# Last token steps reordered on all engines, POOL's weights of tile 9 ahead of its numbers, end counts read early

## The diff under test

On all engines the order of steps 11 to 14 is another. In step 11 VectorE takes tile 11's first normalising before tile 9's statistics, and tile 8's one-hot rows move to step 12; GpSimd takes `rs_h` of tile 11 first, then `rs_a` of tile 10, and last the weights of tile 8. Tile 9's one-hot rows move from step 12 to 13, and its weights on GpSimd from step 12 to behind `rs_a` of tile 11 in step 13. ScalarE squares tile 10 in step 11, and in step 13 copies `xfT` of tile 11 before the exponentials of tile 10; `xf` of tile 11 is written in step 14. TensorE does the logits of tile 11 before the table of tile 9. At the end, GpSimd reads both counts before it waits on either.

```diff
@@ POOL
             def step(s):
-                rstd(s + -2, a_links, ...)
+                if not final(s + -1):
+                    rstd_a(s + -2)
                 rstd_x(s + 2)
+                if not draining(s) or s.off == TILES:
+                    move_numbers(s + -4)
                 if not draining(s):
-                    move_numbers(s + -4)
                     invert_weights(s + -3)
+                if s.off == TILES + 1 and draining(s):
+                    invert_weights(s + -4)
+                    weigh_rows(s + -4)
                 rstd(s, t_links, ...)
                 if has(s + -2):
                     wait(pool, exp_done, (s + -2).n - 1)
-                rstd(s + -2, o_links, ...)
-                if not draining(s):
+                if final(s):
+                    rstd_h(s)
+                    rstd_a(s + -1)
+                    rstd_o(s + -2)
                     weigh_rows(s + -3)
-                rstd(s, h_links, ...)
-                if draining(s):
+                else:
+                    rstd_o(s + -2)
+                    if not draining(s):
+                        weigh_rows(s + -3)
+                    rstd_h(s)
+                if draining(s) and s.off > TILES:
                     move_numbers(s + -4)
                     invert_weights(s + -3)
                     weigh_rows(s + -3)
...
+            blocks = [pool.value_load(over_list[0:1, E + RING + 2 + u:E + RING + 3 + u], ...) for u in range(2)]
             for u in range(2):
-                odd_even = pool.value_load(over_list[0:1, E + RING + 2 + u:E + RING + 3 + u], ...)
-                pool.wait_ge(scattered[u], (odd_even + E // 2) * 16)
+                pool.wait_ge(scattered[u], (blocks[u] + E // 2) * 16)
@@ ACT, drain
-                if s.off == TILES:
-                    square(s + -2)
-                if s.off == TILES + 1:
-                    number_tokens(s + -4)
                 norm_h(s + -1)
                 copy_T(s + -1, xn_transposed, ...)
-                exp(s + -3)
-                add_hx(s + -1)
-                if s.off != TILES + 1:
+                if s.off == TILES:
+                    norm_o(s + -3)
+                    exp(s + -3)
+                    add_hx(s + -1)
                     number_tokens(s + -4)
+                    square(s + -1)
+                copy_T(s + -2, xf_transposed, ...)
                 if s.off == TILES:
                     norm_o(s + -2)
-                    square(s + -1)
-                copy_T(s + -2, xf_transposed, ...)
-                if s.off != TILES:
-                    norm_o(s + -2)
+                else:
+                    exp(s + -3)
+                    if s.off == TILES + 2:
+                        norm_o(s + -3)
+                    number_tokens(s + -4)
@@ ACT, step
+                if final(s):
+                    square(s + -1)
                 copy_T(s + -2, xf_transposed, ...)
...
-                norm_o(s + -2)
+                if not final(s):
+                    norm_o(s + -2)
@@ DVE, drain
-                if norm_o:
+                if s.off == TILES:
+                    route.maximum()
                     norm_o.scale()
                     norm_o.add()
-                if s.off <= TILES + 1:
-                    route.maximum()
+                    before_last = Slots(s + -4)
+                    before_last.hot_low()
+                    before_last.hot_high()
                     route.scale_maximum()
+                    low_xn(s + -1)
                     norm_o.stats()
                     norm_o.aggregate()
                     rank(route)
-                low_xn(s + -1)
-                if s.off == TILES:
                     route.weights()
-                    place_slots(slots)
+                    slots.read()
+                    slots.high()
+                    slots.low()
                 if s.off == TILES + 1:
+                    norm_o.scale()
+                    norm_o.add()
+                    norm_o.stats()
+                    route.maximum()
+                    norm_o.aggregate()
+                    route.scale_maximum()
+                    before_last = Slots(s + -4)
+                    before_last.hot_low()
+                    before_last.hot_high()
+                    rank(route)
                     route.weights()
                     slots.read()
                 if s.off == TILES + 2:
                     route.maximum()
                     route.scale_maximum()
-                    place_slots(Slots(s + -4), False)
-                    rank(route)
+                    before_last = Slots(s + -4)
+                    before_last.high()
+                    before_last.low()
+                    before_last.hot_low()
+                    route.invert()
+                    route.bias()
+                    before_last.hot_high()
+                    route.best()
+                    route.strike()
+                    route.choose()
                     route.weights()
+                    slots.read()
                     place_slots(slots)
+            def last_step(s, norm_h, norm_o, slots):
+                norm_h.stats()
+                norm_h.aggregate()
+                low_xn(s + -1)
+                norm_h.centre()
+                norm_h.scale()
+                norm_h.stats_of_h()
+                slots.read()
+                norm_h.aggregate_h()
+                norm_o.stats()
+                slots.high()
+                norm_o.aggregate()
+                slots.low()
@@ PE, step
-                logits(s + -3)
+                if s.off != TILES + 2 or not draining(s):
+                    logits(s + -3)
...
                     mix(s + -1)
+                    transpose_d(s + -2, h2_ready, h2, p_xfT, ...)
                     if s.off == TILES:
                         positions(s + -3)
                         table(s + -4)
-                    transpose_d(s + -2, h2_ready, h2, p_xfT, ...)
-                    if s.off > TILES:
-                        if s.off == TILES + 2:
-                            positions(s + -4)
+                    if s.off == TILES + 1:
+                        logits(s + -2)
                         table(s + -4)
-                        if s.off == TILES + 2:
-                            pe.wait_ge(pos_read, (s + -3).n)
-                            positions(s + -3)
+                    if s.off == TILES + 2:
+                        positions(s + -4)
+                        table(s + -4)
+                        pe.wait_ge(pos_read, (s + -3).n)
+                        positions(s + -3)
+                    if s.off > TILES + 2:
+                        table(s + -4)
```

More of the change, by code:

```diff
@@ L595, in weigh_rows, with rstd_a, rstd_o, rstd_h @@
                 pool.tensor_scalar(xf[t.slot(2)][0:R, D:ROW], wsel[0:R, 0:E], wfac[0:R, :], SCALE, ALU.mult, ALU.mult).then_inc(wts_ready, 1)
+            def rstd_a(t):
+                rstd(t, a_links, sq_done, mean_sq, 1.1920928955078125e-07, ve_a, rs_a, rs_a_ready)
+            def rstd_o(t):
+                rstd(t, o_links, var_o_ready, mv_o[:, 1:2], 1e-5, ve_o, rs_o[t.slot(2)], rs_o_ready, mv_o[:, 0:1], nm_o, xf_ready)
+            def rstd_h(t):
+                rstd(t, h_links, var_h_ready, mv_h[:, 1:2], 1e-5, ve_h, rs_h, rs_h_ready, mv_h[:, 0:1], nm_h, hx_ready, rs1_h)
             def rstd_x(t):
@@ L600, in step @@
             def step(s):
-                rstd(s + -2, a_links, sq_done, mean_sq, 1.1920928955078125e-07, ve_a, rs_a, rs_a_ready)
+                if not final(s + -1):
+                    rstd_a(s + -2)
                 rstd_x(s + 2)
+                if not draining(s) or s.off == TILES:
+                    move_numbers(s + -4)
                 if not draining(s):
-                    move_numbers(s + -4)
                     invert_weights(s + -3)
+                if s.off == TILES + 1 and draining(s):
+                    invert_weights(s + -4)
+                    weigh_rows(s + -4)
                 rstd(s, t_links, var_t_ready, mv_t[:, 1:2], 1e-6, ve_t, rs_t, rs_t_ready)
@@ L608, in step @@
                     wait(pool, exp_done, (s + -2).n - 1)
-                rstd(s + -2, o_links, var_o_ready, mv_o[:, 1:2], 1e-5, ve_o, rs_o[s.slot(2)], rs_o_ready, mv_o[:, 0:1], nm_o, xf_ready)
-                if not draining(s):
+                if final(s):
+                    rstd_h(s)
+                    rstd_a(s + -1)
+                    rstd_o(s + -2)
                     weigh_rows(s + -3)
-                rstd(s, h_links, var_h_ready, mv_h[:, 1:2], 1e-5, ve_h, rs_h, rs_h_ready, mv_h[:, 0:1], nm_h, hx_ready, rs1_h)
-                if draining(s):
+                else:
[4 more added lines that the diff above has]
+                if draining(s) and s.off > TILES:
                     move_numbers(s + -4)
@@ L713, in _ @@
             over_steps(pool, over_block, count, finish=add_last)
```

(42 more changed lines are left out.)

## The program it belongs to

```python
h = layer_norm(layer_norm(x) @ W + b)                    # 1472 x 512
h = h + attn(layernorm(h))                               # z + rmsnorm(z @ M), M folded from W_in, the state and W_out
xf = layernorm(h)
scores = softmax(xf @ w_cls.T)                           # 64 choices: 32 experts, 32 empty ones
topk_idx = top_k(scores + bias, 8)
w = scores[topk_idx] / (sum + 1e-20) * 1.5
# each expert takes its tokens in order, at most CAP = 256
y = (silu(xe @ w_gate) * (xe @ w_up)) @ w_down           # per expert
h = h + sum(w_routed * y) * (1 + sum(w_empty))
```

## Where the time went without the edit

| what | value |
|---|---|
| time, median of 3 | 430.88 us (430.74 to 431.45) |
| the profiled execution's own time | 431.84 us |
| its span | 430.1 us |
| busy: PE, DVE, ACT, POOL | 85%, 83%, 66%, 47% of the span |
| PE busy, 190 to 200 us | 3.72 of 10 us, granted clock 0.60 |
| PE busy, 200 to 205 us | 1.72 of 5 us, granted clock 0.50 |
| PE busy, 240 to 260 us | 20.00 of 20 us, granted clock 1.00 |
| first matmul of the first expert (chain of waits) | 210.28 us |

### Profiler output for the unedited kernel

One profiled execution on the slowest core, in us unless ns is written; L12 is line 12 of the kernel. 1 busy time (PEld: TensorE's weight loads), 2 busy tenths in 40 slices (PEclk: granted clock), 3 DMA queues, 4 the chain that ended last, 5 costly groups with the idle time before them and its releaser, 6 DMA issues.

```text
span 430.1 us, 7963 instructions
## 1 busy us (share of the span) xinstructions
PE 366.0 (85%) x1837; PEld 301.1 (70%) x1837; DVE 356.8 (83%) x743; ACT 283.4 (66%) x452; POOL 203.7 (47%) x357
## 2 busy tenths in 40 slices
PE   3899899999999999672599999999999999998000
PEld 3687787888888887451478888888888888886000
DVE  3999888999999978767489999999999999996042
ACT  3627247566656655445289999999999999995000
POOL 6322235566666655543725445545445567433100
PEclk9899999999999999785599999999999999999655
DMA  7993977267332111111379999999999999983599
GB/s 271 315 254 95 327 221 237 62 227 234 99 101 75 50 52 47 54 40 39 71 277 300 377 369 363 351 357 388 367 365 392 378 311 380 379 262 53 120 422 350
DMA packets 30554, 101.44 MB, mean 236 GB/s; under 512 B 6731, under 2 KB 7371, under 8 KB 25776
## 3 DMA queue, kind: packets, MB, share of 16 engines
q1 hardware_dynamic: 23552, 90.68, 57.4%
q0 software_dynamic: 6240, 10.10, 11.6%
q10 hardware_dynamic: 720, 0.21, 0.2%
HBM read 88.40 MB, written 18.28 MB: 248 GB/s over the span
## 4 chain that ended last, share of the span: by engine, by line
PE 44%; DMA 5%; DVE 2%; issue 1%; ACT 1%; SPq 1%; POOLq 0%; ACTq 0%; DVEq 0%
PE bank L1703 25%; PE bank L1727 12%; PE bank L1687 4%; DMA ring<-odd_sums 3%; PE bank L1712 2%; DMA sums<-xt,row_idx 1%; DMA small<-token_rows,slot_row 1%; SPq L501 1%; PE bank L1550 0%; DVE ring L1477 0%; ACT m_all L895 0%; DVE hot_lo L1155 0%; DVE attn L1056 0%; ACT id_lo L812 0%; DVE x L1392 0%
## 5 line engine op out<-in xcount | busy, mean ns | idle before, releaser
L1416 DVE TENSOR_TENSOR w_lo<-ring,w_hi 128x1024 fp32r<-128x1024 f32 x38 | 46.3, 1217 | 2.7 <-DMA small<-token_rows,slot_row 2.7
L1421 DVE TENSOR_TENSOR w_lo<-ring,w_hi 128x1024 fp32r<-128x1024 f32 x37 | 45.1, 1218 | 0.0
L1416 DVE TENSOR_TENSOR m_all<-ring,m_all 128x1024 fp32r<-128x1024 f32 x36 | 43.8, 1216 | 0.0
L1703 PE MATMUL bank<-m_all,late 128*128 128x512 f32 x144 | 41.4, 408 | 0.4 <-ACT m_all L895 0.2
L895 ACT CAST w_hi<-ring 128x1024 fp32r<-128x1024 f32 x38 | 40.1, 1056 | 0.0
L901 ACT CAST w_hi<-ring 128x1024 fp32r<-128x1024 f32 x37 | 39.4, 1064 | 0.0
L895 ACT CAST m_all<-ring 128x1024 fp32r<-128x1024 f32 x36 | 38.0, 1057 | 0.2 <-issue 0.2
L640 POOL DMA_INDIRECT small<-token_rows,slot_row x24 | 26.7, 1111 | 10.7 <-issue 10.7
L1703 PEld LDWEIGHTS bank<-m_all,late 128*128 128x128 f32 x144 | 25.8, 190 | 6.1 <-ACT m_all L895 1.2
L1539 PE MATMUL bank<-m_all,late 128*128 128x512 f32 x96 | 27.1, 427 | 0.7 <-ACT late L738 0.7
L1727 PE MATMUL bank<-w_hi,late 128*128 128x512 f32 x74 | 26.2, 434 | 1.1 <-ACT late L913 1.1
(11 more groups left out here) (267 smaller groups left out, 1055.7 us busy)
## 6 DMA issues: line engine op xcount, KB each, us to landing
ring<-in_L_ffn_w_gate_up_dram SPq DMA_DIRECT2D x37, 1024.0 KB, 7.7
ring<-in_L_ffn_w_down_dram SPq DMA_DIRECT2D x37, 512.0 KB, 9.0
xt<-in_x_dram SPq DMA_DIRECT2D x53, 64.0 KB
sums<-h SPq DMA_DIRECT2D x12, 256.0 KB, 2.1
odd_sums<-h SPq DMA_DIRECT2D x12, 256.0 KB, 3.3
token_rows<-xf SPq DMA_DIRECT2D x11, 272.0 KB, 2.1
ring<-sums SPq DMA_DIRECT2D x4, 736.0 KB, 8.1
ring<-odd_sums SPq DMA_DIRECT2D x4, 736.0 KB, 9.4
```

The lines of the kernel that those rows point to most:

```text
L1416: dve.tensor_tensor(wgu_lo[u][:, half, :], wgu[w][:, half, :], wgu_hi[u][:, half, :], ALU.subtract).then_inc(wgu_lo_ready, 1)
L1421: dve.tensor_tensor(wdn_lo[u], wdn[w], wdn_hi[u], ALU.subtract).then_inc(wdn_lo_ready, 1)
L1703: last = pe.matmul(p_gu[u][:, :], (xeT_lo if part == 1 else xeT)[u][:, k, :], (wgu_lo if part == 2 else wgu_hi)[u][:, k, :], start=(part = ...
```

## Forecast, written ahead of the run

The prediction took tile 11's chain of short operations in the token stage's last 30 us as the bound: three waits of about 2.9 us, less 0.6 us given back, plus 0.2 us, left about 2.5 us: 428.4 us, range 426.9 to 429.9.

## Timing with the edit

Change in run time: -0.7%.

After the change the kernel takes 428.38 us (median of 5; 427.06 to 429.09), before it 430.74 us beside it (median of 5). The ratio is 0.993, with a 95% interval of 0.991 to 0.995: faster by 0.5 to 0.9%. The profiled execution of after took 427.77 us, its span is 426.1 us.

A forecast was written before the change was run, and what follows sets the result against it.

The forecast's parts named there:

- the three waits: On tile 11's chain and at the end: late rs_h, rs_a behind tile 9's weights, late second count; about 2.9 us together.
- Tile 11's variance and `rs_h` earlier: VectorE's tile 9 statistics and one-hot rows and GpSimd's tile 8 weights come later: estimated 0.7 us and 0.48 us gained.
- Tile 11's `rs_a` not behind tile 9's weights: Mean square there at 186.97, but GpSimd, weighing tile 9, starts on it at 188.12: 1.15 us to gain.
- The second count read early: At the kernel's end the count is read only after the last addition landed, 404.41 to 404.96: 0.55 us to gain.
- Given back: Tile 9's one-hot rows ahead of tile 10's ranking cost 0.6 us, against some 0.2 us from tile 11's earlier logits' copy.
- the forecast's mechanism: On VectorE, tile 9's moved one-hot rows stand ahead of tile 10's ranking, and that ahead of tile 11's maximum: 0.6 us lost.
- The danger that the forecast named: Lower TensorE clock longer into first experts, later tile 10 ranking and tile 11 row store cancel the gain: about 431.9 us.

## Looking back

### Why the prediction was right, and where its terms were off

The kernel became faster because one chain of small dependent operations for the last token tile lost waits on engines that were doing other tiles' work first, and because a count is no longer read after the last addition. The forecast was 428.4 us and 428.38 us was measured. The chain and the three waits were foreseen; that the two figures agree so closely is luck, since the interval of the gain runs from 2.2 to 3.8 us, and a term of 0.7 to 0.8 us that was not forecast stands beside others that were taken too large. The largest single cause is GpSimd's order: tile 11's `rs_a`, the power that scales its mix, waited 1.15 us behind the weights of tile 9 and now waits 0.18 us. With only the weights of tile 9 put back ahead of tile 11's `rs_a`, the changed kernel took 430.38 us where before took 432.01 us, a ratio of 0.9969 in place of 0.993: 0.39%, or about 1.7 of the 3.0 us (0.7% of 430.74 us), are lost again.

- *Tile 11's variance and `rs_h` earlier, 0.48 us on GpSimd and an estimated 0.7 us on VectorE.* From the end of tile 11's first statistics to the start of `rs_h` it took 4.78 us before and 3.74 us after: 1.04 us for a forecast of 1.18. VectorE gave 0.75 us, GpSimd 0.29 us, since 0.19 us between the engines stays. The forecast had both of tile 8's one-hot rows ahead of the variance; before the change only the first stood there (176.44 to 176.86 us), the other came behind it. With VectorE's and GpSimd's old order of this step put back, the stretch was 4.79 us again, the whole way to the experts 0.7 to 1.2 us longer, and the time 429.52 us beside the same 432.01 us of before.
- *Tile 11's `rs_a` not behind tile 9's weights, 1.15 us.* The wait shrank to 0.18 us, so 0.97 us in the sum. With the weights put back by themselves the wait was 2.22 us: counted from tile 11's first statistics, the other parts bring its mean square forward by 1.73 us and the end of tile 9's weights by only 0.66 us. The terms of a sum taken from one trace add up in the order in which they stand on the chain; each taken out alone is worth something else.
- *The second count read early, 0.55 us.* From the landing of the last addition to the first load of the sums: 1.01 us before, 0.46 us after, and 0.45 us with this part alone, which made the kernel faster by 0.24% (0.11 to 0.37%).
- *Given back, 0.6 us for tile 9's one-hot rows ahead of tile 10's ranking, less 0.2 us for the copy of tile 11's `xfT` ahead of tile 10's exponentials: 0.4 us.* From tile 11's `h2` (its rows after the mix) to its mask, the end of its ranking, the change loses 0.45 us in one trace and nothing in another (7.15 us before, 7.60 and 7.15 after), so the size stays open. What sets the two traces apart is TensorE's clock: the transposes behind `h2` took 1.12 us at a granted clock of 0.50 in the first and 0.66 us at 1.00 in the second, and the copy of `xfT` began 1.22 and 0.75 us behind `h2` (before: 0.95 us). In the second trace the one-hot rows end last (190.54 us, tile 10's exponentials 190.38 us) and the ranking starts at 190.46 us without a wait: the forecast's mechanism, and its 0.2 us. In the first trace the timeline of VectorE and ScalarE shows two waits that end almost together ahead of tile 10's ranking:

```profile
188.50 0.42 DVE L1178 TENSOR_TENSOR hot_hi<-iota_hi,hi 128x512 f16<-128x512 f16 x1
...
188.93 0.20 ACT L771 ACTIVATION_READ_ACCUMULATOR ex<-bank,nmax,rs_o 128x1 f32 x1
...
189.16 0.16 DVE L1121 RECIPROCAL exinv<-exsum 128x1 f32<-128x1 f32 x1 [0.24 <-ACT ex L771]
...
190.49 0.23 DVE L1140 TENSOR_TENSOR mask<-others,ranked 128x64 bf16<-128x64 f32 x1
...
191.48 0.21 DVE L1111 TENSOR_REDUCE lmax<-bank 128x1 f32<-128x64 f32 x1
```

The one-hot rows end at 188.92, and tile 10's exponentials, which stand behind the copy of `xfT` on ScalarE, at 189.13; the ranking (`exinv`) starts at 189.16 and leads to the mask at 190.49 and tile 11's maximum at 191.48. With the rows moved out of the way the ranking waited for the exponentials (4.29 us from `h2` to the maximum, ratio 0.9927); with the exponentials earlier it waited for the rows (4.32 us, ratio 0.9937). Neither alone was told apart from the whole change, but with intervals 0.3 to 0.4% wide these runs could not have shown 0.4 us (0.1%). Both together were not tried.
- *Not in the sum: from `rs_h` to the end of the mix, 8.82 us before and 8.00 to 8.17 us after.* The rows tell what went. Before, in the timeline of TensorE (PE matmuls, PEld weight loads) and VectorE, tile 11's transposes took 1.12 us and the last third of the mix was loaded when `xnT_lo`, the low part of its normalised rows, came, behind tile 9's ranking, at 184.86:

```profile
179.69 1.12 PE L1500 MATMUL bank<-ident,xn 128*128 128x128 f32 x4 [2.31 <-ACT xn L763]
...
184.18 0.68 DVE L1008 TENSOR_TENSOR xnT_lo<-bank,late 128x512 fp32r<-128x512 f32 x1
...
184.91 0.90 PEld L1539 LDWEIGHTS bank<-m_all,xnT_lo 128*128 128x128 f32 x4 [0.38 <-DVE xnT_lo L1008]
...
185.06 1.19 PE L1539 MATMUL bank<-m_all,xnT_lo 128*128 128x512 f32 x4
```

After, same view, the transposes took 0.65 us and `xnT_lo` was there at 180.69, before the mix's first two thirds were through:

```profile
177.70 0.65 PE L1561 MATMUL bank<-ident,xn 128*128 128x128 f32 x4 [1.36 <-ACT xn L783]
...
180.01 0.68 DVE L1031 TENSOR_TENSOR xnT_lo<-bank,late 128x512 fp32r<-128x512 f32 x1
...
181.39 1.61 PEld L1600 LDWEIGHTS bank<-m_all,xnT_lo 128*128 128x128 f32 x4
...
181.81 1.83 PE L1600 MATMUL bank<-m_all,xnT_lo 128*128 128x512 f32 x4
```

The low part ahead of tile 9's ranking took 0.38 us of idle out of TensorE's weight loads; the mix from its first to its last matmul went from 4.77 to 4.61 us. The transposes, 0.47 us shorter, ran at the higher clock level (granted clock 1.00 from 176 to 180 us; before, 0.60 from 178 to 180 us and 0.50 in the next microsecond); when the clock falls in this stretch differs between the runs, and what the new order has to do with it was not isolated. With this term the parts come to 2.9 and 3.4 us in the two traces; the timed runs gave 2.4 us (difference of the medians), 2.9 us on a second chip, 3.0 us by the ratio. The forecast's 2.5 us left out this term and took the first two a little too large.

The danger that the forecast named, a clock that stays low for longer into the first experts and a late store of tile 11's rows, did not come: from the mask to the first gate matmul it takes 12.5 to 12.6 us as before, and the first twelve gate matmuls took 4.74 and 4.35 us in the two traces, before 5.49 us. In two traces with most of the change they took 5.49 us again, so it is not shown that the change shortens them.

### What to carry to other kernels

In a stretch where no engine is full, follow one item's chain and ask at each step what its engine did just before it took that step up; what stands there and can wait is the gain, and it can be read from the trace to some tenths of a microsecond. Moved work lands ahead of something else, so look for what it holds up in its new place, and for a second wait that ends at nearly the same time: with one of the two removed, the other still holds the work. A gain of a tenth of a per cent needs the traces, several of one program, since the timed runs here do not resolve it. Values that are known early should be read into registers ahead of the last wait, not behind it.

### What the runs showed of the hardware

- A count read from SBUF into a GpSimd register cost 0.55 us on the path between two waits; read ahead of them it no longer stood on the path, and the last stretch went from 1.01 to 0.46 us.
- The same program's TensorE clock did not switch at the same place of the work: in two traces of the changed kernel the first expert's gate matmuls started at 207.04 and 208.34 us, and the rise from 1.2 to 2.4 GHz came between 210 and 212 us in both, so the lower level held for longer behind the start in one than in the other. The Trainium skill, "TensorE: Matmul & The Clock Gate", section "What's actually happening", says that the point of the rise varies from run to run of one kernel; the two traces agree.
- What that switch is worth here: the first twelve gate matmuls took from 4.35 to 5.49 us in eight traces, and 5.49 us is all of them at the lower level (granted clock 0.50 from 210 to 214 us before the change). From their end to the issue of the last addition all eight took 183.9 to 184.1 us.
- A higher clock is not always time won: in the trace of the kernel with tile 9's one-hot rows put back, the mix of tile 11 took 3.1 us (granted clock 1.00 from 180 to 183 us) where it took 4.6 us after the change (0.50 from 181 to 183 us), but GpSimd, still at another tile's power, came to `rs_a` 1.21 us after the mean square in place of 0.18 us.
